# A second layer whose first four heads' keys and queries are made in place, with low parts on GpSimd and other products between the maxima

## The chip, the cores and the metric

The program runs on the 8 cores of one Trainium2 chip. Two cores share a sequence of 1024 tokens; in the second layer each works for its own half of the queries. The metric is the device time of the slowest core in microseconds (us).

## What is computed

Two layers, each "normalise, then add attention and a feed-forward part". The first has 8 pairs of heads of 64 and a feed-forward part in FP4 steps; the change touches it only with a few small operations. The second, cut to what matters:

```
xn = layernorm(x)
q, k, v = xn @ w.T + b          # 16 heads of 8
bias = rel_bias[bucket(j - i)]  # changes within 128 positions, constant beyond
out = softmax(q k / sqrt(8) + bias) v  @ wo.T + bo
h   = gelu(xn @ ternary(W1).T + b1)
x   = x + out + h @ ternary(W2).T + b2
```

## The kernel before

**Score rows.** A head has only 8 rows of keys, so the kernel packs more into one product: for each head the 8 rows of the key's high part and the 8 of its low part (what rounding to the reduced 32-bit format leaves), each against high and low query rows, 32 rows in all; then 8 rows of steps (a constant bias by block of keys) against 8 "hot" rows, then one row of ones against a shift. That is 41 rows. `ks_all` and `qs_all` hold them at partition 0 and 64 (index `a`, so two heads stand side by side), for four groups `z` of four heads and, in each, two halves. So a head's rows have to move from the 8 partitions where the projection leaves them to others.

**How they move.** The second layer begins after a barrier of all engines. VectorE normalises (`xn_new`), TensorE transposes, ScalarE and VectorE make `xnT` (own half first). TensorE projects keys ("K", two halves), queries ("Q") and values ("V"), then the feed-forward part's first product ("up"). ScalarE writes the rounded high parts (`k_out[0]`, `q_out[0]`, signalled by `hi_set`), VectorE the low ones in `rest` (`lo_done`). SP saves both for the first four heads to DRAM (`save`, L1233) and loads them back repeated and in place (`spread`, L1220). ScalarE's DMA queue saves the other twelve heads (L1433); SP's loads of these come last. The fixed rows (`hot_rows`, `step_rows`, `one_row`) are loaded by SP as soon as the layer begins.

**Maxima, then shifts.** For a group `z`, TensorE makes 16 score units (`m_score`, two heads by 128 queries by 512 keys, with a product that adds the band of the bias); VectorE takes each unit's row maximum (`m_max`, L1497). `nm_out` takes the minimum of halves, `nm_transpose` turns it (L1332), a copy and two small DMAs by SP (L1255) put it into the 41st row of `qs_all`. Then `score` (L1340, L1346) makes the transposed scores of the group, ScalarE takes their exponentials into `pT` (L1448), `attend` (L1357) multiplies with the values. In the loop over `z` the score units of group `z + 1` lie between the transposed products of `z`. Ahead of the loop stand the 16 units of group 0, and the feed-forward part's second product (`down`, L1306), two before `nm_transpose(0)` and two behind it.

**What sets the order.** Each engine's order is written by hand. PSUM places come from a ring of three (`slot`): task number `n` in the list `tasks` takes place `n % 3`; `ring_claim` waits until the task three before it is `freeing`. TensorE can't start a task until then, nor anything behind it.

## Time and profile before

| | us |
|---|---|
| median of 3 runs | 554.21 |
| lowest and highest | 552.35, 560.35 |
| the profiled execution | 553.0 |
| its span, core 5 (slowest) | 551.2 |
| spans of the 8 cores | 543.7 to 551.2 |
| TensorE busy | 489.0 |
| VectorE, ScalarE, GpSimd busy | 340.8, 308.7, 93.6 |

The time of a run counts the slowest core, from launch to end; the span is counted from the first instruction of that core to its last, so the profiled execution is 1.8 us longer than its span. All times in rows are us from the start of the span. A row of a stretch gives its bounds and length, the busy time of TensorE's products, its weight loads, VectorE, ScalarE and GpSimd (with the number of instructions), TensorE's granted clock (1.00 is 2.4 GHz, 0.50 is 1.2), the DMA engines' share and what they moved. A busy time says how long an engine worked in a stretch, and not that it set the end of it.

### The profile page before, as it was taken

How to read it: one execution, taken by the hardware profiler on the slowest of the kernel's cores; microseconds unless marked ns; L12 is line 12 of the kernel's file. 1: busy time of each engine (PE TensorE's matmuls, PEld its weight loads, DVE VectorE, ACT ScalarE, POOL GpSimd, SP SyncE). 2: the span in 40 equal slices, each digit the busy share in tenths (PEclk: the TensorE clock that was granted, in tenths of full speed). 3: DMA queues.
4: the chain of work that ended last, by engine and by line, in shares of the span. 5: the costliest groups of instructions: out<-in, count | busy, mean ns of one | idle time of the engine just before them, and what ended most of it. 6: DMA issues, size and time to landing. Idle time of an engine off the chain costs nothing. (4 is left out here: it accounts for less than half of the span.)

```text
span 551.2 us, 9203 instructions; the slowest of 8 cores (543.7 to 551.2 us)
## 1 busy us (share of the span) xinstructions
PE 489.0 (89%) x3629; PEld 329.2 (60%) x3629; DVE 340.8 (62%) x522; ACT 308.7 (56%) x617; POOL 93.6 (17%) x100
## 2 busy tenths in 40 slices
PE   2699798999998999999999999984379999999995
PEld 1356676786686687687687787762126534345342
DVE  3459856757738758668677766835167856837300
ACT  1558466857745766756757747533400464554683
POOL 1014425201701703012030030306000000000000
PEclk9959899999998999999999999996855999999999
DMA  7613001400300200300300303844695000000000
GB/s 216 160 13 78 1 1 25 103 1 2 77 1 1 77 2 1 77 2 1 78 1 0 77 2 50 203 108 57 175 131 62 1 1 1 1 2 0 2 1 19
DMA packets 25666, 25.00 MB, mean 45 GB/s; under 512 B 11020, under 2 KB 21168, under 8 KB 25496
## 3 DMA queue, kind: packets, MB, share of 16 engines
q1 hardware_dynamic: 24988, 22.94, 19.8%
q10 hardware_dynamic: 636, 1.48, 0.9%
q8 instruction: 29, 0.48, 0.4%
q14 instruction: 13, 0.11, 0.1%
HBM read 13.23 MB, written 2.76 MB: 29 GB/s over the span
## 5 line engine op out<-in xcount | busy, mean ns | idle before, releaser
L597 PE MATMUL slot<-k_st,q_st 128*128 128x512 f32 (+3 forms) x384 | 110.2, 407 | 4.7 <-DMA k_st<-k_st 4.0
L1448 ACT ACTIVATE pT<-slot 128x1024 f32<-128x1024 f32 x64 | 64.0, 1026 | 77.7 <-PE slot L1346 69.8
L766 ACT ACTIVATE prob<-slot,negmax 128x1024 f32<-128x1024 f32 (+7 forms) x128 | 94.4, 743 | 19.0 <-DVE negmax L925 12.8
L1497 DVE TENSOR_REDUCE nm_half<-slot 128x2 f32<-128x1024 f32 x64 | 75.0, 1220 | 40.6 <-PE slot L1326 36.7
L923 DVE TENSOR_REDUCE negmax<-slot 128x1 f32<-128x1024 f32 (+3 forms) x64 | 65.4, 1022 | 50.1 <-PE slot L599 49.5
L778 ACT ACTIVATE probT<-slot 128x512 f32<-128x512 f32 (+2 forms) x112 | 59.2, 545 | 61.8 <-PE slot L613 61.3
L613 PE MATMUL slot<-ident,prob 128*128 128x128 f32 x576 | 84.4, 281 | 8.5 <-ACT xqT L802 3.2
L597 PEld LDWEIGHTS slot<-k_st,q_st 128*128 128x128 f32 x384 | 65.3, 198 | 28.4 <-issue 19.6
L630 PE MATMUL yspace<-probT,v_sb 128*64 128x128 f32 x1152 | 77.5, 279 | 2.4 <-DVE y_sb L951 2.4
L613 PEld LDWEIGHTS slot<-ident,prob 128*128 128x128 f32 x576 | 64.2, 145 | 15.5 <-ACT r_sb L817 5.0
L630 PEld LDWEIGHTS yspace<-probT,v_sb 128*64 128x64 f32 x1152 | 62.1, 137 | 13.4 <-issue 10.5
L1321 PE MATMUL slot<-ks_all,qs_all 40*128 40x512 f32 x128 | 35.3, 557 | 13.1 <-DMA qs_all<-q_rows 12.3
L925 DVE TENSOR_REDUCE negmax<-slot 128x2 f32<-128x256 f32 (+3 forms) x32 | 25.9, 809 | 26.3 <-PE slot L599 26.1
L532 POOL TENSOR_TENSOR he<-hu,gu 128x352 f32<-128x352 f32 x8 | 7.5, 935 | 164.6 <-DVE hu L976 164.6
L935 DVE COPY probT<-slot 128x512 f32<-128x512 f32 (+1 forms) x48 | 31.6, 659 | 6.1 <-PE slot L613 5.9
L1357 PE MATMUL yspace<-pT,v_all 128*32 128x512 f32 x256 | 34.1, 604 | 0.8 <-ACT pT L1448 0.8
L1321 PEld LDWEIGHTS slot<-ks_all,qs_all 40*128 40x128 f32 x128 | 13.5, 208 | 32.5 <-DMA qs_all<-q_rows 13.2
L1340 PE MATMUL slot<-qs_all,ks_all 41*128 41x512 f32 x128 | 29.9, 479 | 3.0 <-DVE nm_half L1497 2.5
L599 PE MATMUL slot<-causal,identb 128*128 128x128 bf16 x128 | 30.3, 237 | 0.0
L1346 PE MATMUL slot<-band,flip 128*128 128x240 f32 (+2 forms) x160 | 27.7, 295 | 0.0
L1346 PEld LDWEIGHTS slot<-band,flip 128*128 128x128 f32 x160 | 20.9, 189 | 10.9 <-issue 10.9
L766 ACT ACTIVATION_READ_ACCUMULATOR prob<-slot,negmax 128x1 f32 x128 | 26.4, 206 | 0.0
(211 smaller groups left out, 615.0 us busy)
## 6 DMA issues: line engine op xcount, KB each, us to landing
...
ks_all<-k_rows SPq DMA_DIRECT2D x4, 384.0 KB, 11.8
...
k_rows<-k_out ACTq DMA_DIRECT2D x2, 384.0 KB
qs_all<-q_rows SPq DMA_DIRECT2D x4, 192.0 KB, 18.0
q_rows<-q_out ACTq DMA_DIRECT2D x3, 192.0 KB
```

The source lines that it names most:

```text
L597: nc.tensor.matmul(ps[:, base + o:base + o + m], q_st[it % 2][a][:, i * P:(i + 1) * P], k_st[it % 2][a][r][:, o:o + m], start=(r == 0), st ...
L613: last = nc.tensor.transpose(ps[:, x0:x0 + P], prob_at(k)[:, a, c:c + P], ident[:, :])
L630: last = nc.tensor.matmul(ybank[a * HS:(a + 1) * HS, q], v_sb[it % 2][:, kt, a * HS:(a + 1) * HS], probT_at(k)[:, a, kt * P:(kt + 1) * P], ...
L766: op = nc.scalar.activation(prob_at(k)[:, a, 0:w], at_slot(task)[:, base:base + w], ACT.Exp, bias=negmax[:, pos, a:a + 1], accum_out=sums[ ...
L778: frees(nc.scalar.activation(probT_at(k)[:, heads[0]:heads[-1] + 1, o:e], src, ACT.Copy), task)
L923: nc.vector.tensor_reduce(negmax[:, pos, a:a + 1], at_slot(task)[:, 0:w], AX.X, ALU.max, negate=True).then_inc(neg_ready, 1)
L935: frees(nc.vector.tensor_copy(probT_at(k)[:, heads[0], o:e], at_slot(task)[:, 0:e - o]), task)
L1321: last = nc.tensor.matmul(ps[:, a * BANK:(a + 1) * BANK], qs_all[own, z, p, i * P:(i + 1) * P], ks_all[own, z, p, h * BANK:(h + 1) * BANK] ...
L1346: last = nc.tensor.matmul(ps[:, a * BANK + o:a * BANK + o + w], turning[:, :], band[:, 4 * z + 2 * hp + a, k, x:x + w], start=False, stop= ...
L1357: last = nc.tensor.matmul(ymain[32 * j:32 * j + 32, :], v_all[:, kt, 4 * z + j, :], pT[j // 2][kt % PT_DEEP][:, j % 2, :], start=(kt == 0) ...
L1448: freeing(nc.scalar.activation(pT[hp][kt % PT_DEEP][:, :, :], ring(("x", z, n))[:, :].rearrange("p (j t) -> p j t", t=BANK), ACT.Exp), ("x ...
L1497: freeing(nc.vector.tensor_reduce(nm_half[:, h, :, p * QT + i], ring(("m", z, u))[:, :].rearrange("p (a t) -> p a t", t=BANK), AX.X, ALU.m ...
```

## The change

Group 0 no longer goes through DRAM. `w_own` holds, for each of its two halves, the query and key weights with each head's 8 columns repeated four times and zeros elsewhere, so that one projection leaves a head's 32 rows in place. Rows of the fixed kind, and the biases, come from a tile that ScalarE begins (`q_begun`, `k_begun`: the negated bias in rows of low parts, 0 elsewhere) and into which SP loads fixed rows. VectorE ends the rows with two operations (`own_part`): the first writes `product x less + begun`, rounded, where `less` is -1 in rows of low parts and 0 elsewhere; the second adds `product + bias`. So rows of high parts hold the rounded value and rows of low parts what rounding left. `less`, `b_own` and `start_at` are made once in the first layer, the biases loaded there by eight small DMAs.

The other twelve heads go the old way, but: ScalarE reads each projection twice (rounded, and whole into `k_x`, `q_x`) and frees the ring place; GpSimd subtracts; SP does all saves. The values are copied by ScalarE and get their bias from GpSimd (`v_biased`). "V", "up" and "down" move in between the score units of group 0; `nm_transpose(0)` follows all of them. The fixed rows of groups 1 to 3 are loaded after those of group 0.

```diff
+    sp.wait_ge(own_clear, 1)
+    with nc.allow_non_contiguous_dma(reason="a bias to one value a partition, once"):
+        for m, b in enumerate((bq1, bk1)):
+            for a in range(2):
+                for g in range(2):
+                    o = (2 * g + a) * HD1
+                    sp.dma_start(b_own[a * HALF:a * HALF + 4 * HD1, m, g:g + 1],
+                                 b[o:o + HD1].unsqueeze(1).unsqueeze(0).broadcast_to([4, HD1, 1])).then_inc(own_in, 16)
...
+        if k == 13:
+            dve.wait_ge(own_in, 16 * 8)
+            nc.vector.tensor_scalar(b_own[:, 0, :], b_own[:, 0, :], HD1 ** -0.5, None, ALU.mult).then_inc(start_set, 1)
+            halves = ident[:, :].rearrange("p (a x) -> p a x", a=2)
+            nc.vector.tensor_reduce(less[:, 0:1], halves[:, :, HD1:3 * HD1], AX.XY, ALU.add, negate=True).then_inc(less_set, 1)
+            nc.vector.tensor_reduce(less[:, 1:2], ident[:, :].rearrange("p (a n x) -> p a n x", a=2, n=4)[:, :, 0:2, HD1:2 * HD1], AX.XYZ, ALU.add,
+                                    negate=True).then_inc(less_set, 1)
+            dve.wait_ge(start_set, 1)
+            dve.wait_ge(less_set, 2)
+            for m in range(2):
+                nc.vector.tensor_scalar(start_at[:, m, :], b_own[:, m, :], less[:, m:m + 1], None, ALU.mult).then_inc(start_set, 1)
...
-tasks = ["T", ("K", 0), ("K", 1), "Q", "V"] + [("up", f) for f in range(0, FC, 2)] + [("m", 0, u) for u in range(MU)]
+tasks = ["T", ("q own", 0), ("k own", 0), ("q own", 1), ("K", 0), ("k own", 1), ("K", 1), "Q", ("m", 0, 0), ("m", 0, 1), "V", ("m", 0, 2), ("m", 0, 3), ("up", 0),
+         ("m", 0, 4), ("m", 0, 5), ("up", 2)] + [("m", 0, u) for u in range(6, MU)]
...
+    def fixed(q_rows_of, k_rows_of, heads, signals):
+        pieces = step_rows.rearrange("(h m) r t -> m r h t", m=2)
+        for a in range(2):
+            o = a * HALF + 4 * HD1
+            sp.dma_start(q_rows_of(o, STEPS), hot_rows.unsqueeze(1).broadcast_to([STEPS, heads.stop - heads.start, NQ])).then_inc(signals[0], 16)
+        sp.wait_ge(started, 4)
+        for a in range(2):
+            o = a * HALF + 4 * HD1
+            sp.dma_start(k_rows_of(o, STEPS), pieces[a][:, heads, :]).then_inc(signals[1], 16)
+            o = a * HALF + SHIFT
+            sp.dma_start(k_rows_of(o, 1).rearrange("r h (c t) -> r (h c) t", t=NQ),
+                         one_row.unsqueeze(1).broadcast_to([1, 2 * (heads.stop - heads.start), NQ])).then_inc(signals[1], 16)
+    sp.wait_ge(started, 2)
+    fixed(lambda o, n: q_begun[o:o + n, :, :], lambda o, n: k_begun[o:o + n, :, :], slice(0, 2), (hot_in, steps_in))
+    fixed(lambda o, n: qs_all[o:o + n, 1:QUADS, :, :].rearrange("r g h t -> r (g h) t").bitcast(F32),
+          lambda o, n: ks_all[o:o + n, 1:QUADS, :, :].rearrange("r g h t -> r (g h) t").bitcast(F32), slice(2, 2 * QUADS), (fixed_in, fixed_in))
...
+    def save(rows, r, part, saved):
+        sp.dma_start(rows[4:HEADS, r], part[4 * HD1:C, :].bitcast(F32)).then_inc(saved, 16)
...
     sp.wait_ge(hi_set, 2)
-    save(k_rows, 0, k_out[0], 0, 1, keys_saved)
+    save(k_rows, 0, k_out[0], keys_saved)
     sp.wait_ge(lo_done, 2)
-    save(k_rows, 1, k_out[1], 0, 1, keys_saved)
+    save(k_rows, 1, k_out[1], keys_saved)
     sp.wait_ge(hi_set, 3)
-    save(q_rows, 0, q_out[0], 0, 1, queries_saved)
-    save(q_rows, 2, q_out[0], 0, 1, queries_saved)
+    save(q_rows, 0, q_out[0], queries_saved)
+    save(q_rows, 2, q_out[0], queries_saved)
     sp.wait_ge(lo_done, 3)
-    save(q_rows, 1, q_out[1], 0, 1, queries_saved)
-    for n, (g0, g1) in enumerate(((0, 1), (1, QUADS))):
-        sp.wait_ge(qk_saved[n][0], 32)
-        spread(ks_all, k_rows, (0, 0), g0, g1)
-        sp.wait_ge(qk_saved[n][1], 48)
-        spread(qs_all, q_rows, (0, 1), g0, g1)
+    save(q_rows, 1, q_out[1], queries_saved)
+    sp.wait_ge(keys_saved, 32)
+    spread(ks_all, k_rows, (0, 0))
+    sp.wait_ge(queries_saved, 48)
+    spread(qs_all, q_rows, (0, 1))
+    sp.wait_ge(hot_in, 16 * 2)
+    sp.wait_ge(steps_in, 16 * 4)
     sp.wait_ge(fixed_in, 16 * 6)
...
+    nc.gpsimd.memset(w_own[:, :, :, :], 0.0).then_inc(w_clear, 1)
+    pool.wait_ge(w_clear, 1)
+    for m in range(2):
+        for g in range(2):
+            dst = w_own[:, m, g, :].rearrange("c (a n d) -> c a n d", a=2, d=HD1)[:, :, 0:4, :]
+            src = w4T[:, m, 2 * g * HD1:2 * (g + 1) * HD1].rearrange("c (a d) -> c a d", a=2)
+            nc.gpsimd.tensor_copy(dst, src.unsqueeze(2).broadcast_to([C, 2, 4, HD1])).then_inc(w_set, 1)
...
+    for task, x, (hi, lo), o in ((("K", 0), k_x, k_out, 0), (("K", 1), k_x, k_out, BANK), ("Q", q_x, q_out, 0)):
+        ring_freed(pool, task)
+        nc.gpsimd.tensor_tensor(lo[:, o:o + BANK], x[:, o:o + BANK], hi[:, o:o + BANK].bitcast(F32), ALU.subtract).then_inc(lo_done, 1)
+    ring_freed(pool, "V")
+    nc.gpsimd.tensor_tensor(v_all[:, :, :, 0:HD1], v_all[:, :, :, 0:HD1],
+                            bv_row[:, :].rearrange("p (j d) -> p j d", d=HD1).unsqueeze(1).broadcast_to([P, TPB, HEADS, HD1]), ALU.add).then_inc(v_biased, 1)
+    pool.wait_ge(v_biased, 1)
...
+    def own_queries(g):
+        ps = ring_claim(pe, ("q own", g))
+        filling(nc.tensor.matmul(ps[:, 0:NQ], w_own[:, 0, g, :], xnT[:, 0:NQ], start=True, stop=True), ("q own", g))
+    def own_keys(g):
+        ps = ring_claim(pe, ("k own", g))
+        for h in range(2):
+            pe.wait_ge(xnT_set, h + 1)
+            last = nc.tensor.matmul(ps[:, h * BANK:(h + 1) * BANK], w_own[:, 1, g, :], xnT[:, h * BANK:(h + 1) * BANK], start=True, stop=True)
+        filling(last, ("k own", g))
+    def others_keys(h):
         ps = ring_claim(pe, ("K", h))
         filling(nc.tensor.matmul(ps[:, 0:BANK], w4T[:, 1, :], xnT[:, h * BANK:(h + 1) * BANK], start=True, stop=True), ("K", h))
-    ps = ring_claim(pe, "Q")
...
-            pe.wait_ge(qk_in[int(z > 0)], 16 * LOADS)
+            if z:
+                pe.wait_ge(qk_in, 16 * LOADS)
             pe.wait_ge(band_in, 16 * 4)
-            pe.wait_ge(fixed_in, 16 * 6)
+            if z:
+                pe.wait_ge(fixed_in, 16 * 6)
+        if z == 0 and u % (2 * QT) == 0:
+            pe.wait_ge(first_set, 2 * (p + 1))
...
+    pe.wait_ge(w_set, 4)
+    pe.wait_ge(xnT_set, 1)
+    own_queries(0)
+    own_keys(0)
+    own_queries(1)
+    others_keys(0)
+    own_keys(1)
+    others_keys(1)
+    others_queries()
     for u in range(MU):
         m_score(0, u)
-    for t in range(QT // 2):
-        down(t)
+        if u == 1:
+            values()
+        elif u in (3, 5):
+            up(u - 3)
+        elif u in DOWN_AFTER:
+            down(DOWN_AFTER.index(u))
     nm_transpose(0)
-    for t in range(QT // 2, QT):
-        down(t)
...
-                    ring_freed(pe, "V")
+                    pe.wait_ge(v_biased, 1)
...
+    def start(m, dst, n):
+        for g in range(2):
+            nc.scalar.activation(dst[:, g, :], x_tok[:, :, :].rearrange("p t c -> p (t c)")[:, 0:n], ACT.Identity, scale=0.0,
+                                 bias=start_at[:, m, g:g + 1]).then_inc(started, 1)
+    start(0, q_begun, NQ)
     act.wait_ge(std_ready, 1)
     act.wait_ge(moment1, 2)
     nc.scalar.activation(std2[:, :], moments[:, :, 1], ACT.Sqrt, bias=eps_col[:, 0:1]).then_inc(std_ready, 1)
+    start(1, k_begun, T)
...
+    def both(task, m, hi, x, o):
+        ring_filled(act, task)
+        nc.scalar.activation(hi[:, o:o + BANK], ring(task)[:, 0:BANK], ACT.Identity, bias=bqk[:, m:m + 1]).then_inc(hi_set, 1)
+        freeing(nc.scalar.activation(x[:, o:o + BANK], ring(task)[:, 0:BANK], ACT.Identity, bias=bqk[:, m:m + 1]), task)
     for h in range(2):
-        ring_filled(act, ("K", h))
-        nc.scalar.activation(k_out[0][:, h * BANK:(h + 1) * BANK], ring(("K", h))[:, 0:BANK], ACT.Identity, bias=bqk[:, 1:2]).then_inc(hi_set, 1)
-    ring_filled(act, "Q")
-    nc.scalar.activation(q_out[0][:, :], ring("Q")[:, 0:NQ], ACT.Identity, bias=bqk[:, 0:1]).then_inc(hi_set, 1)
+        both(("K", h), 1, k_out[0], k_x, h * BANK)
+    both("Q", 0, q_out[0], q_x, 0)
+    ring_filled(act, "V")
+    act.wait_ge(v_set, 2)
+    freeing(nc.scalar.activation(v_all[:, :, :, 0:HD1], ring("V")[:, :].rearrange("p (t j d) -> p t j d", j=HEADS, d=HD1), ACT.Copy), "V")
     for f in range(0, FC, 2):
         ring_filled(act, ("up", f))
         for n in range(2):
...
         freeing(op, ("up", f))
-    act.wait_ge(lo_done, 3)
-    for rows, r, part, saved in ((k_rows, 0, k_out[0], 0), (k_rows, 1, k_out[1], 0), (q_rows, 0, q_out[0], 1), (q_rows, 2, q_out[0], 1), (q_rows, 1, q_out[1], 1)):
-        act.dma_start(rows[4:HEADS, r], part[4 * HD1:C, :].bitcast(F32)).then_inc(qk_saved[1][saved], 16)
...
     dve.wait_ge(xnT_set, 2)
     freeing(dve.engine_nop(), "T")
-    def rest(n, m, hi, lo, task, o):
-        dve.wait_ge(hi_set, n + 1)
-        cols = slice(o, o + BANK)
-        nc.vector.scalar_tensor_tensor(lo[:, cols], ring(task)[:, 0:BANK], bqk[:, m:m + 1], hi[:, cols].bitcast(F32), ALU.add, ALU.subtract).then_inc(lo_done, 1)
-        dve.wait_ge(lo_done, n + 1)
-        freeing(dve.engine_nop(), task)
-    for h in range(2):
-        rest(h, 1, *k_out, ("K", h), h * BANK)
-    rest(2, 0, *q_out, "Q", 0)
-    ring_filled(dve, "V")
-    dve.wait_ge(v_set, 2)
-    freeing(nc.vector.tensor_tensor(v_all[:, :, :, 0:HD1], ring("V")[:, :].rearrange("p (t j d) -> p t j d", j=HEADS, d=HD1),
-                                    bv_row[:, :].rearrange("p (j d) -> p j d", d=HD1).unsqueeze(1).broadcast_to([P, TPB, HEADS, HD1]), ALU.add), "V")
+    def own_part(kind, m, g):
+        dst, n = ((qs_all, NQ), (ks_all, T))[m]
+        rows, ps, begun = dst[:, 0, g, :], ring((kind, g))[:, 0:n], (q_begun, k_begun)[m]
+        ring_filled(dve, (kind, g))
+        nc.vector.scalar_tensor_tensor(rows, ps, less[:, m:m + 1], begun[:, g, :], ALU.mult, ALU.add).then_inc(first_step, 1)
+        dve.wait_ge(first_step, 2 * g + m + 1)
+        nc.vector.scalar_tensor_tensor(rows, ps, b_own[:, m, g:g + 1], rows.bitcast(F32), ALU.add, ALU.add).then_inc(first_set, 1)
+        dve.wait_ge(first_set, 2 * g + m + 1)
+        freeing(dve.engine_nop(), (kind, g))
+    def own_parts(g):
+        dve.wait_ge(hot_in, 16 * 2)
+        own_part("q own", 0, g)
+        dve.wait_ge(steps_in, 16 * 4)
+        own_part("k own", 1, g)
+    own_parts(0)
+    own_parts(1)
     def m_max(z, u):
```

How this stands on TensorE, from the second layer's first transposes to the first score units; before (L1283 transposes, L1288 and L1290 keys and queries, L1293 values, L1299 up, L1321 and L1326 score units):

```order
L1288 MATMUL slot<-xnT,w4T 128x512 x2
L1290 MATMUL slot<-xnT,w4T 128x512
L1293 MATMUL slot<-w4T,xnT 128x128 x8
L1299 MATMUL slot<-xnT,W1T 128x512 x4
L1321 MATMUL slot<-ks_all,qs_all 128x512 x2
L1326 MATMUL slot<-bandT,flipb 128x128 x2
L1321 MATMUL slot<-ks_all,qs_all 128x512 x2
L1326 MATMUL slot<-bandT,flipb 128x112 x2
```

and now (L1361 and L1367 the products with `w_own`, L1371 and L1375 the other heads' keys and queries, L1413 and L1418 score units, L1380 values):

```order
L1361 MATMUL slot<-xnT,w_own 128x512
L1367 MATMUL slot<-xnT,w_own 128x512 x2
L1361 MATMUL slot<-xnT,w_own 128x512
L1371 MATMUL slot<-xnT,w4T 128x512
L1367 MATMUL slot<-xnT,w_own 128x512 x2
L1371 MATMUL slot<-xnT,w4T 128x512
L1375 MATMUL slot<-xnT,w4T 128x512
L1413 MATMUL slot<-ks_all,qs_all 128x512 x2
L1418 MATMUL slot<-bandT,flipb 128x128 x2
L1413 MATMUL slot<-ks_all,qs_all 128x512 x2
L1418 MATMUL slot<-bandT,flipb 128x112 x2
L1380 MATMUL slot<-w4T,xnT 128x128 x8
```

Values and "up" stood ahead of the first score unit and now stand behind the second and later ones; six products with `w_own` came in ahead.

VectorE, from the end of `xnT` to the first maximum; before (ISA is an instruction that only signals that a place is free):

```order
L1483 SCALAR_TENSOR_TENSOR k_out<-slot,bqk,k_out 128x512
L1485 ISA
L1483 SCALAR_TENSOR_TENSOR k_out<-slot,bqk,k_out 128x512
L1485 ISA
L1483 SCALAR_TENSOR_TENSOR q_out<-slot,bqk,q_out 128x512
L1485 ISA
L1491 TENSOR_TENSOR v_all<-slot,bv_row 128x128x8
L1497 TENSOR_REDUCE nm_half<-slot 128x2 x16
```

and now:

```order
L1599 SCALAR_TENSOR_TENSOR qs_all<-slot,less,q_begun 128x512
L1601 SCALAR_TENSOR_TENSOR qs_all<-slot,b_own,qs_all 128x512
L1603 ISA
L1599 SCALAR_TENSOR_TENSOR ks_all<-slot,less,k_begun 128x1024
L1601 SCALAR_TENSOR_TENSOR ks_all<-slot,b_own,ks_all 128x1024
L1603 ISA
L1599 SCALAR_TENSOR_TENSOR qs_all<-slot,less,q_begun 128x512
L1601 SCALAR_TENSOR_TENSOR qs_all<-slot,b_own,qs_all 128x512
L1603 ISA
L1599 SCALAR_TENSOR_TENSOR ks_all<-slot,less,k_begun 128x1024
L1601 SCALAR_TENSOR_TENSOR ks_all<-slot,b_own,ks_all 128x1024
L1603 ISA
```

Three low parts and the value sum left the queue; eight operations on group 0's rows, four of them 1024 wide, stand there ahead of the 16 maxima.

SP, from the end of the fixed rows to the shifts; before:

```order
L1224 DMA qs_all<-hot_rows 8x8x512
L1226 DMA ks_all<-step_rows 8x8x1024
L1229 DMA ks_all<-one_row 1x16x512
L1233 DMA k_rows<-k_out 4x8x1024 x2
L1233 DMA q_rows<-q_out 4x8x512 x3
L1220 DMA ks_all<-k_rows 16x2x1024 x4
L1220 DMA qs_all<-q_rows 16x2x512 x4
L1220 DMA ks_all<-k_rows 16x6x1024 x4
L1220 DMA qs_all<-q_rows 16x6x512 x4
```

and now:

```order
L1272 DMA ks_all<-step_rows 8x6x1024
L1274 DMA ks_all<-one_row 1x12x512
L1282 DMA k_rows<-k_out 12x8x1024 x2
L1282 DMA q_rows<-q_out 12x8x512 x3
L1290 DMA ks_all<-k_rows 16x6x1024 x4
L1290 DMA qs_all<-q_rows 16x6x512 x4
```

The loads for group 0 are gone, and the saves are of twelve heads, all on this queue.

## Rows read from the trace of the kernel before

**Rows 1.** The page's first line: span and slowest core.
```profile
span 551.2 us, 9203 instructions; the slowest of 8 cores (543.7 to 551.2 us)
```

**Rows 2.** Stretches, core 5: length, five engines busy, clock, DMA share, GB/s.
```profile
372.90:381.34 8.44, 2.23 (x8) 1.43 (x8) 6.01 (x27) 3.01 (x5) 8.20 (x5) 0.57 0.48 61
...
390.86:403.18 12.32, 0.00 (x1) 0.00 (x1) 0.00 (x0) 2.55 (x3) 0.00 (x0) 0.65 0.78 214
403.18:420.03 16.85, 16.06 (x53) 5.89 (x53) 15.69 (x14) 0.00 (x0) 0.00 (x0) 0.50 1.04 116
...
426.39:551.20 124.81, 115.42 (x732) 52.49 (x731) 61.76 (x64) 66.52 (x69) 0.00 (x0) 1.00 0.01 3
```

**Rows 3.** Chain that ended last, in order: start, length, what.
```profile
386.32 4.83 DMA k_rows<-k_out
...
398.24 4.89 DMA qs_all<-q_rows
```

**Rows 4.** Timeline of VectorE: start, us, operation, count, idle time before.
```profile
380.54 1.41 DVE L1475 SCALAR_TENSOR_TENSOR xnT<-slot,late,of_late 128x512 f32<-128x512 f32 x2 [1.93 <-ACT of_late L1419]
384.18 0.75 DVE L1483 SCALAR_TENSOR_TENSOR k_out<-slot,bqk,k_out 128x512 fp32r<-128x512 f32 x1 [2.23 <-ACT k_out L1422]
...
387.46 1.22 DVE L1491 TENSOR_TENSOR v_all<-slot,bv_row 128x1024 f32<-128x1024 f32 x1 [0.31 <-PE slot L1293]
404.34 18.19 DVE L1497 TENSOR_REDUCE nm_half<-slot 128x2 f32<-128x1024 f32 x16 [15.65 <-PE slot L1326]
```

**Rows 5.** Timelines of ScalarE and GpSimd.
```profile
375.31 0.30 ACT L1415 ACTIVATE std<-moments,eps_col 128x8 f32<-128x8 f32 x1 [0.96 <-DVE moments L1463]
379.82 1.27 ACT L1419 ACTIVATE of_late<-slot,late 128x512 f32<-128x512 f32 x2 [4.20 <-PE slot L1283]
383.46 0.69 ACT L1422 ACTIVATE k_out<-slot,bqk 128x512 fp32r<-128x512 f32 x1 [2.37 <-PE slot L1288]
...
381.46 1.27 POOL L1274 TENSOR_TENSOR x_own<-part,bsum 128x512 f32<-128x512 f32 x1
```

**Rows 6.** Timeline of TensorE.
```profile
381.34 3.44 PE L1288 MATMUL slot<-xnT,w4T 128*128 128x512 f32 x4 [1.56 <-DVE xnT L1475]
...
385.47 1.95 PE L1293 MATMUL slot<-w4T,xnT 128*128 128x128 f32 x16
...
420.03 3.78 PE L1306 MATMUL yspace<-W2T,h_sb 128*128 128x128 f32 x16
...
427.04 0.51 PE L1321 MATMUL slot<-ks_all,qs_all 40*128 40x512 f32 x2
...
427.68 0.51 PE L1340 MATMUL slot<-qs_all,ks_all 41*128 41x512 f32 x2
...
428.75 0.50 PE L1321 MATMUL slot<-ks_all,qs_all 40*128 40x512 f32 x2
...
429.18 0.38 PE L1326 MATMUL slot<-bandT,flipb 128*128 128x240 bf16 x2
```

**Rows 7.** By stretch as rows 2; the first of core 5, the others of core 0.
```profile
384.00:386.00 2.00, 2.00 (x9) 1.22 (x8) 1.21 (x2) 1.16 (x3) 0.00 (x0) 0.92 0.51 53
...
382.00:387.00 5.00, 4.63 (x6) 2.05 (x7) 1.82 (x4) 1.49 (x3) 1.67 (x2) 0.50 0.55 63
...
393.00:397.00 4.00, 0.00 (x0) 0.00 (x0) 0.00 (x0) 1.26 (x2) 0.00 (x0) 1.00 0.94 210
```

**Rows 8.** Timeline of SP's DMA issues.
```profile
394.66 4.37 SPq L1220 DMA_DIRECT2D qs_all<-q_rows  x4
399.16 1.76 SPq L1220 DMA_DIRECT2D ks_all<-k_rows  x4
...
424.42 1.34 SPq L1255 DMA_DIRECT2D qs_all<-nmT  x2
```

**Rows 9.** DMA issues by line: count, KB each, median us to landing.
```profile
ks_all<-k_rows SPq DMA_DIRECT2D x4, 384.0 KB, 11.8
...
qs_all<-q_rows SPq DMA_DIRECT2D x4, 192.0 KB, 18.0
```

65 lines of the change are left out of this document (40 added, 25 removed).

## The prediction

> **What bounds the kernel now.** I read the page first: a span of 551.2 us on core 5, the slowest [rows 1]. Then busy time by stage. The second layer's long loop over heads (426.39 to the end) keeps TensorE busy 115.42 of 124.81 us at full clock. Ahead of it TensorE does nothing from 390.86 to 403.18, and then works 16.85 us at a granted clock of 0.50, the lower level of 1.2 GHz [rows 2]. The chain of work that ended last says what it waits for: a save of the keys' low parts to DRAM (4.83 us from issue to landing), issues on SP, then the last load of the queries' rows (4.89) [rows 3]. VectorE takes the idle time up: it ends its value copy at 388.68 and starts its first score maximum at 404.34; its 16 maxima then run back to back in 18.19 us, 1.137 each [rows 4]. So the stage from 381.34 to the first transposed score product at 427.68 is idle 12.3, maxima 18.2, a TensorE tail of down products, and little else. Only that stage is touched in any size; beyond 427.68 the order of work is the old one.
>
> **The first heads' round trip goes.** The twelve microseconds go with it, but VectorE now makes the rows. An operation with two tensors and a scalar on 512 columns takes 0.75 [rows 4]. On 1024 columns I estimate 1.29: the nearest row is the sum into v_all, 1024 wide, with 1.22 [rows 4]; twice 0.75, 1.50, is the bound above. Each group of two head pairs needs 2 x 0.75 and 2 x 1.29, with small gaps 4.2 us; both groups 8.4, all ahead of the first maximum in VectorE's queue. Taken away there are three low parts (3 x 0.75) and the value sum (1.22).
>
> Start: ScalarE gets two writes of 512 columns in the 0.96 that it sat idle before the square root at 375.31, from 374.35. At 0.69 for the first and 0.58 for a second behind it (1.27 for two) [rows 5] they end at 375.65: everything behind slips by about 0.35. The 1024-column writes (about 2.0 us) end near 378.0, before the transposes are full (380.1; now ScalarE reads them from 379.82).
>
> TensorE: a product over 128 rows and 512 columns costs 1.72 at half clock (3.44 for two, of two instructions each) [rows 6], so 0.86 at full. With the first query product at 381.7: filled 383.4; first keys (two products, the second at full clock if the clock comes back 2.9 us after work begins, as on core 5, where it is 0.92 in 384 to 386 [rows 7]) 386.0; second queries 386.9. VectorE: queries 383.55 to 385.15, keys 386.1 to 388.75, queries to 390.4. The second keys need the ring slot that the first keys leave, 388.8: TensorE 388.9 to 390.6, VectorE 390.7 to 393.35. The ring slot of the first score product is the same one, so it starts at 393.45 and the first maximum at 394.2 instead of 404.34: 10.1 us earlier. If the clock returns only after 5 us, as on core 0 [rows 7], it is 0.9 less. The fixed rows (hot, step, one) for these heads wait for ScalarE; SP issues the last at about 380, 208 KB at the 61 GB/s of such rows [rows 2] is 3.4 us: landed by 383.5, needed at 386. SP's wait for ScalarE holds only the other fixed rows (624 KB, in by 391) and the saves, which start at 392. GpSimd makes `w_own` first, one fill of 512 and four small copies: under 4 us by the 1.27 of a sum over 512 [rows 5], so by 377, needed at 381.7; its sums then end by 386.5 instead of 382.73, its first low part is due at 389.2.
>
> **The maxima stage.** Into it go the values (1.95, of which 0.16 lies over the next start, so 1.79 [rows 6]), two "up" pairs (1.72 each) and four down products. Two downs (16 instructions) took 3.78 at half clock [rows 6]; at full that is 0.95 each. Score units cost 0.64 with a band of 112 or 128 (from 427.04 to the next start, 427.68) and 0.80 with one of 240 (428.75 to 429.56) [rows 6]; without a band 0.43, an estimate from the two products. All at full clock: 16 units about 10.3, others 9.0, together 19.3 beside VectorE's 18.2. Walked through the three slots: maxima 0 and 1 run 394.2 to 396.5; the values hold TensorE to 396.55, so maximum 2 starts at 397.4; up 0 makes 0.5 of idle, up 2 makes 0.85; both wait for ScalarE, which must free the values' place (one copy, 1.0 us or little more) and up's (two of 0.69); from unit 6 (403.5) on, VectorE is never short of more than 0.1. Last maximum ends near 415.0, where it was 422.53: 7.6 earlier. The bubbles of 2.3 us are what interleaving costs, and the down products that used to stand behind the maxima no longer do.
>
> **What is late next.** The first transposed product needs the shifts: minimum, transpose, copy and a DMA. Before, that DMA was issued at 424.42 and TensorE went on at 427.68 without a wait behind the downs and two units [rows 6, 8]: it lands in 3.3 or less. Copy at 416.0, issue 416.1, landing by 419.4, perhaps two us sooner. Before, the second pair of downs covered this.
>
> Ahead of it stand the score units of the next heads, which need the other twelve heads' rows through DRAM. These are untouched in size: 4 x 384 KB of keys and 4 x 192 KB of queries, 2304 KB [rows 9]. They moved at 116 GB/s with all DMA engines busy (share 1.04) [rows 2]: 19.9 us. Before, SP issued them from 399.16 [rows 8], and at this rate they were in by about 420. When can SP issue them now? Keys' second half: product 390.6 to 391.45, two reads by ScalarE of 0.69 each to 392.8, GpSimd's difference of 1.27 [rows 5] to 394.15, save issued. I add the 4.83 of [rows 3]; the save is three times larger, but the line has no other loads on it, so I keep 3.5 to 5: issue at 397.7 to 399.2. Queries' saves, out at 396.8, land by 401, while the keys still have ten microseconds to move. So the rows are in at 417.6 to 419.1, some two us before the old time: SP's queue and GpSimd are slow enough that the twelve heads hardly come sooner. Then two units of 0.64 and the transposed product at 418.9 to 420.4.
>
> Both ends meet: the first transposed product at **419.9**, 7.8 us before 427.68. The rest costs nothing: GpSimd adds the value bias to v_all by 401 (first used at 428), five small operations of VectorE and eight small loads in layer one lie in idle stretches (at worst some 1.3 us, if the five hold a maximum up there), and the saves move from ScalarE's queue to SP's, where nothing is queued behind them but the loads that need them.
>
> **The skill against the row.** GpSimd's sum at 381.46 (1.27) began while VectorE's two operations of 380.54 ran; these took 1.41 together, no more than two of the 0.75 that one took with GpSimd idle [rows 5, 4]; so I charge nothing for the three low parts on GpSimd. The Trainium skill, "Perfetto Trace Analysis", section Optimizing Scalar/DVE Operations, says the two share a port into SBUF, so that moving work between them might not help; this trace does not show it for these shapes, and I price it as a rival.
>
> **The sum.** Core 5 stands for all: the same stage is in each, and core 5 is the last. The profiled execution took 553.0 us for its span of 551.2. Less 7.8 it is 545.2. The median of the runs is 554.21, 1.2 above; forecast **546.4 us**, 1.4% less.
>
> **Rivals.**
> 1. *Half clock.* The new stage leaves TensorE idle twice for about 1.1 us (387.8 and 392.3) and starts with short products. For it: from 403.18 to 420.03 TensorE was busy 16.06 of 16.85 us and yet stayed at 0.50 [rows 2]: once low, such a stage doesn't lift it. Against it: on core 0 the clock stayed at 1.00 through 4 us of no work, and rose after 5 us of nearly steady work [rows 7]; the new holes are far shorter. Price: the first products end at 397.2, the stage is TensorE's own (16.1 + 3.6 + 7.0 + 7.5 = 34.2), 431.4, then the transpose and two units at half clock: 433.9, which is 6.2 later than now: 560.6, slower. It decides from where more than about half of the stage (14 of 26 us lost) runs low. Chance 0.10.
> 2. *Rows late.* GpSimd slower on the low parts, or three-times-larger saves on one queue taking 1.2 us of issue each: keys' loads from 402, rows in at 422, product at 423.4, gain 4.3: 549.9. Chance 0.15. For it: SP's issues stretched to 4.37 us for four when the line was full [rows 8].
> 3. *Shared port.* Each low part holds VectorE for its 1.27: maxima end at 418.8, shifts land by 423.2, gain 4.5: 549.7. Chance 0.04. The Trainium skill page above is where this comes from.
> 4. *Rows early.* Without the first heads' loads beside them the rows land by 416.5; then the units end at 417.8 and the shifts land by 419.4; I take the middle, 418.7, gain 9.0: 545.2. Chance 0.13.
> The forecast has 0.56, and 0.02 is left for layer one losing something.
>
> **Numbers.** A difference of 2% (11 us) is about what a measurement of this kernel can tell from none; my gain stays under it in every case, and passes it only if two errors add up. The range 543.5 to 553.5 holds the forecast with its own 6.5 to 9 us, rivals 2 to 4 and a spread of the median; it leaves out the half clock. Faster by over 2%: 0.07; within 2%: 0.91; slower by over 2%: 0.02 (the half clock gives 1.1%).
>
> **What would show it.** Right: no idle time of TensorE over 2 us between the first products and the loop; first maximum near 394; granted clock 1.00 through the maxima stage; last maximum near 415; the units of the next heads waiting 1 to 4 us (from 415.6) for a load of qs_all or ks_all, at 100% DMA share. Wrong: 0.50 in the stage, GpSimd operations much over 1.3 us, keys' loads issued after 400, or a first maximum past 397 for want of the fixed rows.

## The result: slower, by the clock of the loop

The changed kernel took 573.44 us (median of four runs, 570.64 to 581.71), the kernel before 553.56 on the same chip: ratio 1.032, 95% interval 1.016 to 1.047. It is slower, though whether by more than 2% is open. The forecast was 546.4, and the range ended at 553.5. Medians here are of all runs, while ratios and their intervals leave out the runs that a slow state of the chip lengthened (over 1.5% above the fastest, or with one die behind the other).

The first rows of the page after answer to [rows 1]; PEclk is TensorE's granted clock in 40 slices of the span, in tenths.

```profile
span 572.5 us, 9265 instructions; the slowest of 8 cores (550.3 to 572.5 us)
...
PE   3699789999998999999999999758969999999995
...
PEclk9899889999998999999999999958965555899999
```

The cores end 22 us apart, where they were 7.5 apart before. The slice row shows why: behind slice 30 of core 2, the slowest here, TensorE is busy nine tenths and more at half its clock. The same by stretch of core 2, columns as in [rows 2] (length, busy TensorE, weight loads, VectorE, ScalarE, GpSimd, clock, DMA share, GB/s):

```profile
394.34:417.06 22.72, 19.76 (x104) 11.87 (x104) 18.47 (x16) 6.12 (x7) 3.42 (x2) 0.92 0.92 160
417.06:422.38 5.32, 1.85 (x9) 0.70 (x9) 3.50 (x5) 0.00 (x0) 0.00 (x0) 0.71 0.04 8
422.38:440.00 17.62, 17.62 (x62) 8.86 (x62) 7.46 (x7) 5.12 (x5) 0.00 (x0) 0.50 0.00 0
440.00:490.00 50.00, 49.84 (x185) 21.14 (x187) 19.88 (x20) 16.49 (x17) 0.00 (x0) 0.50 0.00 1
490.00:500.00 10.00, 10.00 (x64) 4.12 (x56) 6.50 (x6) 4.27 (x5) 0.00 (x0) 0.95 0.00 0
422.38:572.50 150.12, 142.04 (x723) 62.99 (x723) 59.05 (x61) 66.72 (x69) 0.00 (x0) 0.77 0.01 3
```

The loop over groups, which the change does not touch, took 123.5 us from its first transposed product on core 5 before (124.81 from 426.39, at 1.00 [rows 2]) and takes 150.12 at a mean of 0.77. It begins at 0.50 and stays there for 68 us. Other cores are luckier: core 0 comes back between 436 and 440, and its loop takes 129.5.

```profile
420.84:436.00 15.16, 15.16 (x55) 8.15 (x56) 8.60 (x8) 4.85 (x5) 0.00 (x0) 0.50 0.00 0
436.00:440.00 4.00, 4.00 (x26) 1.65 (x18) 1.72 (x2) 1.29 (x2) 0.00 (x0) 0.86 0.00 0
440.00:550.30 110.30, 101.25 (x651) 45.17 (x649) 49.96 (x54) 60.36 (x63) 0.00 (x0) 1.00 0.01 3
```

What stands ahead of the loop is in TensorE's timeline (start, length, operation, count, idle before and what ended it), core 2; it answers to [rows 6]. L1393 is the last down product, L1413 a score unit, L1424 the transpose of the negated maxima, L1432 the first transposed product.

```profile
413.11 1.06 PE L1393 MATMUL yspace<-W2T,h_sb 128*128 128x128 f32 x8
414.10 0.49 PE L1413 MATMUL slot<-ks_all,qs_all 40*128 40x512 f32 x2
417.30 0.28 PE L1424 MATMUL yspace<-ident,nm 128*16 128x128 f32 x1 [2.70 <-DVE nm L1626]
418.42 0.50 PE L1413 MATMUL slot<-ks_all,qs_all 40*128 40x512 f32 x2 [0.85 <-DMA qs_all<-q_rows]
...
422.38 0.79 PE L1432 MATMUL slot<-qs_all,ks_all 41*128 41x512 f32 x2 [2.39 <-DMA qs_all<-nmT]
```

The last down product ends at 414.2. Then TensorE waits 2.70 for the last maximum, 0.85 for the others' rows and 2.39 for the shifts; the first unit still takes 0.50, the first transposed product 0.79, its length at the lower level. On other cores the wait for the rows alone is up to 5.79 (core 3). Before, the second block of 16 down products and the units behind it led into the loop [rows 6], and it began at 1.00. This row of the kernel before, core 5, stands between the two long ones of [rows 2]; TensorE has no hole in it:

```profile
420.00:426.39 6.39, 6.39 (x37) 6.17 (x35) 2.98 (x5) 0.00 (x0) 0.00 (x0) 0.59 0.10 13
```

The stage itself, as medians over the eight cores of each profiled run, from the same marks of the timelines:

| us | before | after | forecast |
|---|---|---|---|
| first op of the layer to first xnT | 7.64 | 8.93 | +0.35 |
| xnT to first maximum | 22.06 | 14.14 | 13.3 |
| first maximum to minimum nm | 18.33 | 22.74 | 20.9 |
| minimum nm to its transposed copy nmT | 1.38 | 0.55 | 0.8 |
| copy nmT to first transposed product | 2.98 | 5.83 | 3.9 |
| first op of the layer to first transposed product | 52.2 | 51.9 | 7.8 less |
| first transposed product to the end | 123.6 | 129.8 | unchanged |

So two things happened: of the 7.8 us a median of 0.2 was left at the door of the loop, and the loop lost clock: against the median before, 5.9 to 6.3 us on six cores, 13.5 on core 7 and 26.6 on core 2, which sets the time.

### The profile page after: what moved, and what is told of

It is laid out like the page before. It is cut to its first block and busy times, and to the rows that moved or that the text cites. A ratio compares the mean times of both kernels' runs of the same rounds, so it can differ in the third digit from the quotient of the medians.

```text
span 572.5 us, 9265 instructions; the slowest of 8 cores (550.3 to 572.5 us)
## 1 busy us (share of the span) xinstructions
PE 514.0 (90%) x3641; PEld 338.2 (59%) x3641; DVE 348.0 (61%) x531; ACT 314.6 (55%) x625; POOL 101.0 (18%) x110
## 3 DMA queue, kind: packets, MB, share of 16 engines
q1 hardware_dynamic: 25284, 23.07, 18.3%
## 5 line engine op out<-in xcount | busy, mean ns | idle before, releaser
L630 PE MATMUL slot<-ident,prob 128*128 128x128 f32 x576 | 83.0, 278 | 9.1 <-ACT r_sb L834 3.2
L630 PEld LDWEIGHTS slot<-ident,prob 128*128 128x128 f32 x576 | 62.9, 142 | 16.4 <-ACT r_sb L834 5.0
L1449 PE MATMUL yspace<-pT,v_all 128*32 128x512 f32 x256 | 41.7, 732 | 0.6 <-ACT pT L1561 0.6
L1413 PE MATMUL slot<-ks_all,qs_all 40*128 40x512 f32 x128 | 37.2, 590 | 2.3 <-DVEq L1603 1.2
L1432 PE MATMUL slot<-qs_all,ks_all 41*128 41x512 f32 x128 | 35.2, 563 | 4.2 <-DMA qs_all<-nmT 2.4
L1438 PEld LDWEIGHTS slot<-band,flip 128*128 128x128 f32 x160 | 26.9, 239 | 14.6 <-issue 14.6
L1438 PE MATMUL slot<-band,flip 128*128 128x240 f32 (+2 forms) x160 | 34.9, 351 | 0.0
L1432 PEld LDWEIGHTS slot<-qs_all,ks_all 41*128 41x128 f32 x128 | 13.9, 222 | 28.2 <-issue 18.1
L1413 PEld LDWEIGHTS slot<-ks_all,qs_all 40*128 40x128 f32 x128 | 14.1, 222 | 25.9 <-issue 20.5
## 6 DMA issues: line engine op xcount, KB each, us to landing
band<-x_vals SPq DMA_DIRECT2D x1, 2048.0 KB, 18.3
ks_all<-k_rows SPq DMA_DIRECT2D x4, 384.0 KB, 10.0
k_rows<-k_out SPq DMA_DIRECT2D x2, 384.0 KB
```

The source lines that it names most:

```text
L630: last = nc.tensor.transpose(ps[:, x0:x0 + P], prob_at(k)[:, a, c:c + P], ident[:, :])
L1413: last = nc.tensor.matmul(ps[:, a * BANK:(a + 1) * BANK], qs_all[own, z, p, i * P:(i + 1) * P], ks_all[own, z, p, h * BANK:(h + 1) * BANK] ...
L1432: last = nc.tensor.matmul(ps[:, a * BANK:(a + 1) * BANK], ks_all[own, z, hp, kt * P:(kt + 1) * P], qs_all[own, z, hp, :], start=True, stop ...
L1438: last = nc.tensor.matmul(ps[:, a * BANK + o:a * BANK + o + w], turning[:, :], band[:, 4 * z + 2 * hp + a, k, x:x + w], start=False, stop= ...
L1449: last = nc.tensor.matmul(ymain[32 * j:32 * j + 32, :], v_all[:, kt, 4 * z + j, :], pT[j // 2][kt % PT_DEEP][:, j % 2, :], start=(kt == 0) ...
```

## The experiments

Theory A: TensorE's waits ahead of the loop drop its clock, and the loop then runs low for long. The rivals: the order of the down products costs time of its own; the new rows or GpSimd's part disturb the loop; the density of work decides. In all kernels that say so, the unused products compute nothing that is read.

**The down products put back.** From the changed kernel, two ahead of the transpose and two behind:

```
-                    elif u in DOWN_AFTER:
-                        down(DOWN_AFTER.index(u))
+                for t in range(QT // 2):
+                    down(t)
                 nm_transpose(0)
+                for t in range(QT // 2, QT):
+                    down(t)
```

> The changed kernel with one edit: the four down products leave the maxima and stand again two ahead of the transposition of the maxima and two behind it, as in the kernel before. Theory A (TensorE's idle end of the stage lowers the clock, and the loop then runs its first 16 to 68 us at 0.50): TensorE waits less at the end, 1.9 us of work at full clock on each side of the transposition; the clock is 1.00 when the loop begins on most cores or comes back within a few us, the slowest core spans about 547 to 551, total 549 to 553, and no core stands out by 15 us. Theory B (the loop is slow because the other heads' rows or the shifts come late): nothing but the wait at its start changes, 570 to 574, with one core 15 us above the others. If the rest of the wait for the rows (2 to 6 us less 1.9) is enough to lower the clock, A gives something between.

Measured: 567.23 (559.4 to 574.7), ratio to before 1.017 (1.009 to 1.025), so above the 549 to 553 of theory A and between the two theories. The clock is at 0.50 for some 7 to 10 us among the maxima (score units there wait 0.2 to 0.4 us for VectorE), comes back to 1.00 under the down products on every core, and falls again on seven of the eight. Core 2, whose down products run from 417.10 to 422.7:

```profile
416.00:420.00 4.00, 4.00 (x17) 3.19 (x16) 3.78 (x5) 0.00 (x0) 0.00 (x0) 0.50 0.92 120
420.00:424.00 4.00, 4.00 (x30) 3.08 (x28) 1.49 (x3) 0.00 (x0) 0.00 (x0) 0.91 0.05 9
...
428.00:432.00 4.00, 4.00 (x15) 2.19 (x16) 2.49 (x3) 1.26 (x2) 0.00 (x0) 0.50 0.00 0
```

Behind the down products TensorE waited on these seven: 0.95 to 1.59 us for the shifts on three, 2.33 to 2.93 for the others' rows on four. Core 6 had no such wait, stayed at 1.00 and ended at 547.1; the others at 551.4 to 567.4. TensorE's timeline of core 2, with the wait between the two:

```profile
424.99 0.50 PE L1432 MATMUL slot<-qs_all,ks_all 41*128 41x512 f32 x2 [0.95 <-DMA qs_all<-nmT]
```

So the place of the down products is not what costs time by itself. Put back, they lift the clock, and the wait behind them, which the kernel before did not have, loses it again.

**Unused products in the waits.**

```
+                def fill(n):
+                    for _ in range(n):
+                        nc.tensor.matmul(misc[:, :], W1T[:, 0:P], xnT[:, 0:NQ], start=True, stop=True)
+                fill(3)
                 nm_transpose(0)
+                pe.wait_ge(misc_free, 1)
+                fill(4)
```

> The changed kernel, with seven products of 128 rows and 512 columns that nobody reads added on TensorE: three ahead of the transposition of the maxima (2.6 us at full clock, where it waits 2.7 for VectorE) and four behind it (3.4 us, where it waits 0.9 to 5.8 for the other heads' rows). They compute nothing that is used. Theory A: with nothing else changed the granted clock stays 1.00 into the loop, the loop's first 68 us run as before, total 545 to 550, 23 to 28 below the changed kernel. Theory B: added work can only cost, 572 to 576.

Measured: 566.46, ratio 1.024 (1.021 to 1.027), spans 545.1 to 564.5: the time missed the 545 to 550 of theory A, and hides a clean split. Five cores were at 1.00 from 404 on and ended at 545.1 to 549.9; cores 1, 2 and 5 fell at 422 to 426. TensorE's timeline of core 5, then of core 0:

```profile
415.48 3.70 PE L1480 MATMUL yspace<-xnT,W1T 128*128 128x512 f32 x8 [0.43 <-DVEq L1641]
420.35 0.51 PE L1413 MATMUL slot<-ks_all,qs_all 40*128 40x512 f32 x2 [1.17 <-DMA qs_all<-q_rows]
...
423.14 0.79 PE L1413 MATMUL slot<-ks_all,qs_all 40*128 40x512 f32 x2
```

```profile
415.81 3.70 PE L1480 MATMUL yspace<-xnT,W1T 128*128 128x512 f32 x8 [0.43 <-DVEq L1641]
419.44 0.51 PE L1413 MATMUL slot<-ks_all,qs_all 40*128 40x512 f32 x2
...
423.69 0.75 PE L1413 MATMUL slot<-ks_all,qs_all 40*128 40x512 f32 x4
```

The filler (L1480) ended too early for the rows on cores 1, 2 and 5 (waits of 0.95, 1.63 and 1.17 us) and not on the others (0 to 0.18). Exactly the three fell; their loops took 132.8 to 142.9 us, those of the five 124.0 to 124.4. The program and the rows' way are the same on all eight. The three differ in one thing more: their clock had not dipped among the maxima, so that stage took 21.2 us, where it took 22.7 to 22.8 on the five, and the filler behind it ended sooner. The run with all waits filled, below, parts the two: six of its cores took 21.2 there, had no wait and kept the clock. So it is the wait.

**The kernel before with its down products moved.** Nothing else of the change: all four ahead of its first score unit.

> The kernel before with one edit: all four down products stand ahead of the first score unit, where TensorE is idle for 12 us, so that nothing stands between the last score unit and the loop but the transposition. Its round trip of the first heads is untouched. A count of idle time says 3 to 4 us are won (the second pair of downs leaves the path to the loop; shifts then bind): about 550. Theory A: the clock is 0.50 when the loop begins, as in the changed kernel, and stays there 16 us or more: slower than the kernel before by 5 to 25 us, 558 to 578, one core standing out.

Measured: 567.12 (559.5 to 572.4), ratio 1.018 (1.009 to 1.027), within the 558 to 578 of theory A. The loop began as before (44.7 us behind the first xnT, 44.5 before), and the kernel lost 14 us by the medians, 10 by the ratio. Core 1 of it:

```profile
400.00:420.00 20.00, 16.32 (x53) 5.78 (x53) 18.43 (x18) 0.00 (x0) 0.00 (x0) 0.50 0.96 111
420.00:440.00 20.00, 19.31 (x68) 9.43 (x68) 10.45 (x10) 5.12 (x5) 0.00 (x0) 0.50 0.01 1
440.00:470.00 30.00, 29.83 (x115) 11.33 (x113) 10.10 (x10) 11.24 (x11) 0.00 (x0) 0.50 0.00 1
```

Without the down products between the maxima and the loop, the 0.50 of [rows 2] simply goes on into it, to 436 at the least; the loops took 129.4 to 143.5 us. That settles that neither the new rows nor GpSimd is needed for the loss.

**GpSimd behind the normalisation.** From the changed kernel, one wait:

```
+                pool.wait_ge(xn_set, 2)
                 nc.gpsimd.memset(v_all[:, :, :, :], 0.0)
```

> The changed kernel with one edit: GpSimd waits for VectorE's normalisation before it clears v_all (3.5 us) and makes its own sums. In the changed kernel the second of the eight normalising operations took 1.70 us and ended as GpSimd's clearing did. If GpSimd holds VectorE's two-operand operations within SBUF, the eight take 2.7 us or less instead of 3.86, and xnT starts 7.5 to 7.8 us after the layer's first operation instead of 8.93. If the long one has another cause, 8.9 stays. The total says little, as the loop's clock decides it.

Measured: 568.8 in one run; the start of the layer to the first xnT is 7.21 to 7.22 on all cores, where it was 8.93 (I had expected 7.5 to 7.8). VectorE and GpSimd on core 2, before, after, and with the wait:

```profile
372.59 2.72 DVE L1469 TENSOR_SCALAR xn_new<-x_tok,moments,rstd 128x128 f32<-128x128 f32 x8
...
369.56 3.52 POOL L1264 MEMSET v_all<- 128x4096 f32 x1 [15.40 <-POOLq L119]
```

```profile
374.30 3.86 DVE L1582 TENSOR_SCALAR xn_new<-x_tok,moments,rstd 128x128 f32<-128x128 f32 x8
...
372.40 3.52 POOL L1328 MEMSET v_all<- 128x4096 f32 x1
```

```profile
375.29 2.14 DVE L1583 TENSOR_SCALAR xn_new<-x_tok,moments,rstd 128x128 f32<-128x128 f32 x8
...
377.49 3.52 POOL L1329 MEMSET v_all<- 128x4096 f32 x1 [4.03 <-DVE xn_new L1583]
```

The eight operations take 2.14 us with GpSimd quiet, and 3.86 with its clearing of v_all beside them. One line's durations in the changed kernel, shortest, median and longest in ns, and the first of the eight alone:

```profile
L1582 DVE TENSOR_SCALAR xn_new<-x_tok,moments,rstd x8: 335/613/1702, 374.3 to 377.6; 128x128 f32<-128x128 f32 x8
...
374.30 1.70 DVE L1582 TENSOR_SCALAR xn_new<-x_tok,moments,rstd 128x128 f32<-128x128 f32 x1
```

The first took 1.70 us, to 376.00, while the clearing ran to 375.92. `w_own` (0.53 and 0.76 us) had pushed that clearing later, into VectorE's way; the kernel before, with 2.72 us for the eight, had had a smaller piece of it. The Trainium skill, "SBUF — State Buffer", section Who interferes with whom, has it that the two engines share one pair of ports as an exclusive lock, which some forms of VectorE's operations take, held for a whole instruction; the trace agrees, with 0.08 us between the two ends. Of the 1.7 us that the wait gives back, 1.36 is this operation (1.70 less 0.34); the rest lies in later ones of the eight, which ran beside GpSimd's next operations. My rival 3 put the lock on the low parts; it was on the clearing of v_all, which my sums do not name. The time did not improve: the loop lost its clock as before (cores 0, 2 and 5 until about 472).

**All waits filled**, with GpSimd's wait kept: three unused products ahead of the transpose, seven behind. Beside it the same without the seven, and a third with twelve products behind all waits only:

```
                             if z == 0:

                                 pe.wait_ge(v_biased, 1)
+                                fill(12)
                         score(z, n)
```

> The changed kernel with two edits: GpSimd clears the values' buffer only behind VectorE's second normalised half, and TensorE has three unused products ahead of the transpose of the negated maxima and seven behind it (about 6.1 us at full clock by 0.86 us for two, where the run before had four, 3.7 us); they write a bank that nothing reads then. Theory A (TensorE's clock falls in the waits of about 1 us and more ahead of the loop over the groups, and then stays at half for 16 to 68 us of full work): no core has such a wait left, every core enters the loop at 1.00 and keeps it, so that all eight end at 543 to 549 us and the slowest core's time is 546 to 550, below the kernel before (552.8) and 16 to 20 us below the run with four products behind. Rival B (the earlier start of the loop, or the low parts on GpSimd, lets the clock fall inside the loop itself): two or three cores still fall to 0.50 behind 425 and the time stays at 560 to 567. Rival C (the density of the work itself decides, and more filler makes it worse): all cores fall, over 570.

> As the run beside it, but without the seven products behind the transpose: only the wait for the maxima is filled, the wait for the others' rows and the shifts, some 3 to 6 us, is left. Theory A: it is the last wait ahead of the loop that decides, so nearly all cores (6 to 8) enter the loop at 0.50, as in the changed kernel, and the time is 560 to 575. If the wait for the maxima were the one that counts, most cores would keep 1.00 and the time would be under 552.

> The changed kernel with GpSimd's clearing of the values' buffer behind VectorE's second normalised half, and twelve unused products right behind the wait for the shifts, ahead of the first transposed score product: dense work over all rows of the array, 5.2 us at full clock and 10.3 at half, in the place of the 6.4 us of down products and others with which the kernel before enters its loop. All waits stay. Theory A in its strong form (dense work of some 6 to 10 us lifts the clock again): the clock falls in the wait and comes up during the products, all cores run the loop at 1.00 and end at about 545.5 plus 5.2 to 10.3 us, 551 to 556. If dense work does not lift it (the low clock lasts 16 to 68 us whatever runs), the low cores stay low to 434 or later and the products come on top: 570 to 580.

Measured: 551.94, ratio 0.997 (0.995 to 0.999) for the first, with spans of 544.5 to 550.4 and every core's clock at 1.00 from 400 on to 480. The time I expected, 546 to 550, was 2 us too low, the spans 1.4. The loop of core 3, the slowest:

```profile
426.02:550.40 124.38, 115.02 (x725) 52.65 (x723) 60.59 (x63) 66.52 (x69) 0.00 (x0) 0.98 0.01 3
```

Without the seven (567.18 in the profiled run) all eight cores entered the loop at 0.50, as theory A said; the wait that counts is the last. With twelve behind the waits, 563.89, where I had 551 to 556: the twelve took 11.6 to 12.8 us, and I had counted 5.2 to 10.3, one instruction for each where it has two. There the clock had fallen in the wait and came back under the filler; core 1:

```profile
416.00:420.00 4.00, 0.00 (x0) 0.00 (x0) 0.19 (x1) 0.00 (x0) 0.00 (x0) 0.50 0.73 84
420.00:424.00 4.00, 3.59 (x10) 1.67 (x11) 2.36 (x2) 0.00 (x0) 0.00 (x0) 0.50 0.02 4
424.00:428.00 4.00, 4.00 (x10) 1.86 (x9) 0.00 (x0) 0.00 (x0) 0.00 (x0) 0.94 0.00 0
428.00:440.00 12.00, 11.75 (x46) 5.56 (x44) 3.92 (x4) 2.92 (x3) 0.00 (x0) 1.00 0.00 0
```

All eight cores did so, and seven loops took 123.3 to 123.5 us, the eighth 126.5. So the down products behind the maxima did two things in the kernel before: they filled a wait, and they lifted the clock for the loop. On all eight cores the clock was back 2 to 5 us behind the first unused product. In the loop itself, with TensorE as busy, cores that entered it low or fell at its door took 14 us at the least and 68 at the most; why is open, since no run here varied the loop's own work.

**The others' rows.** With the clock held the kernel was still no faster than before by more than 0.3%. The first transposed product stood 7.9 us behind the copy nmT, since the filler had to cover the rows' landing. SP's issues, changed kernel, core 2, answering to [rows 8]:

```profile
392.29 2.69 SPq L1282 DMA_DIRECT2D k_rows<-k_out  x2
395.02 3.24 SPq L1282 DMA_DIRECT2D q_rows<-q_out  x3
399.14 1.72 SPq L1290 DMA_DIRECT2D ks_all<-k_rows  x4
```

The loads go out 18.6 to 19.5 us behind the first xnT; [rows 4, 8] give 18.62 for core 5 before. The first heads' trip is gone, and yet they come no sooner: the others' keys stand in TensorE's order behind the first heads'. So I projected them first, and cut the filler to five, then three. A control keeps the old order with five:

```
                 own_queries(0)
+                others_keys(0)
                 own_keys(0)
-                own_queries(1)
-                others_keys(0)
+                others_keys(1)
+                own_queries(1)
                 own_keys(1)
-                others_keys(1)
                 others_queries()
```

> The run with filler over all waits, with two more edits: TensorE projects the other heads' keys ahead of the first heads' (order: first queries, others' keys first half, first keys, others' keys second half, second queries, second keys, others' queries), and five unused products behind the transpose in the place of seven (1.7 us less). Theory A, with the DMA line as the second bound (the others' rows take about 20 us from the first load and TensorE can't go on without them): the keys' second half is ready some 2 to 3 us earlier, so the loads are issued 2 to 3 us earlier from the normalisation, the first maximum comes 0.9 to 1.7 later, and the rows are in before the five products end: no wait over 0.5 us, all cores at 1.00, stage from first normalised transpose to first transposed product 43.4 to 44.5 us where it was 44.3; 550 to 552. If the saves' own issue or GpSimd sets the loads, they come no earlier, the wait returns on two or three cores, these fall to 0.50 and the time is 560 to 568.

> The control for the run beside it: filler over all waits, with five unused products behind the transpose in the place of seven, and the old order of projections. Without any filler the others' rows let the first transposed product start 4.8 to 8.1 us behind the copy of the maxima; five products cover 6.15. Theory A: cores with a wait under 0.5 us (five or so) keep 1.00 and end 1.7 us earlier, about 543 to 548; two or three have waits of 0.5 to 1.9 us and fall to 0.50, 552 to 565; the time 555 to 566. A rival by which the clock doesn't depend on these waits gives 550.

> The run with the other keys first, with three unused products behind the transpose in the place of five, 1.7 us less at full clock. There the DMA engines were through with the others' rows 0.3 us before (core 0) to 1.5 us behind (core 2) the copy of the maxima, and the first score unit of the next heads stood 4.9 us behind it. Theory A: with three products it stands 3.2 us behind the copy with no wait for rows; what is left is the shifts' own transfer, about 3.6 us behind its issue, of which 0 to 0.5 us is a wait too short to drop the clock: all cores at 1.00, each 1.5 us earlier, the time 549.5 to 551, ratio about 0.994. If waits return on some cores (over 0.9 us) they fall and the time is 555 or more.

| unused products behind | order | time | ratio | waits for rows |
|---|---|---|---|---|
| 7 | old | 551.94 | 0.997 (0.995 to 0.999) | none |
| 5 | old | 553.18 | 0.999 (0.996 to 1.001) | 1.36 and 0.44 on cores 5 and 6 |
| 5 | others' keys first | 552.06 | 0.997 (0.995 to 1.000) | none |
| 3 | others' keys first | 548.89 | 0.991 (0.988 to 0.994) | none |

In the control core 5's loop took 126.2 us and core 6's 126.6, both with a dip to 0.50 of some 7 us in it, and the expected 555 or more did not come: these falls were short. Core 5's began 7.8 us behind its wait and core 6's 39 us behind, so that neither is shown to come from it; core 1, which had no such wait, had a dip as well (125.0). So a wait of TensorE explains most falls at the loop's door in these runs, and not those inside it. With the others' keys first and five products the loads went out 16.3 to 16.7 us behind the first xnT on six cores and 15.3 on two, and the first transposed product came at 42.8 to 43.5, where 43.4 to 44.5 was expected; in the profiled run, what held the time at 552 was a dip inside the loop on core 6 (126.5 us, and its span of 551.1 is the longest by 2.9). Core 7 had one too (126.5). With three products the time came out 0.6 under what I expected, though not with all cores at 1.00. The last version, core 2, SP and then TensorE:

```profile
394.81 1.94 SPq L1290 DMA_DIRECT2D ks_all<-k_rows  x4
...
415.53 1.38 SPq L1312 DMA_DIRECT2D qs_all<-nmT  x2
```

```profile
415.55 2.84 PE L1481 MATMUL yspace<-xnT,W1T 128*128 128x512 f32 x6 [0.43 <-DVEq L1642]
418.32 0.50 PE L1414 MATMUL slot<-ks_all,qs_all 40*128 40x512 f32 x2
...
419.60 0.49 PE L1433 MATMUL slot<-qs_all,ks_all 41*128 41x512 f32 x2
```

No wait for rows is left on any core, and one of 0.25 for the shifts on core 0; the first transposed product stands 4.4 to 4.8 us behind the copy. Core 2 fell all the same, inside the loop:

```profile
426.00:432.00 6.00, 6.00 (x26) 2.92 (x24) 2.95 (x3) 2.05 (x2) 0.00 (x0) 0.50 0.00 0
```

Its last wait ahead of that was 0.20 us for VectorE; core 4 had 0.19 at the same place and stayed at 1.00. What brings on such a dip is open. Its price on core 2 is about 2 us (a loop of 126.3). This kernel beats the one before by 0.9% and, by the two ratios, the changed one by 4%.

## Why the prediction was wrong

**What bounds the kernel** was read rightly, but on core 5 alone. There the first xnT to the first transposed product took 47.14 us; the median of eight cores is 44.5. Ahead of its first maximum it lost 1.7 us more than the median. Of my 7.8 us, 2.6 were this core's own.

**Own rows** were right in every duration: 0.75 and 1.28 where I had 0.75 and 1.29, the first maximum 13.96 us behind xnT on core 5 for 13.3.

**The start** slips by 1.29, not 0.35: mostly the shared port, not ScalarE's writes. GpSimd's work was costed for when it ends, not for whom it meets.

**The maxima stage** took 21.2 us on three cores, near the 20.9 forecast, and 22.7 to 22.8 on five. The values tell the two apart: 2.01 us on the three (I had 1.95), 3.15 to 3.60 on the five, where the clock fell to 0.50 for them. Core 2, TensorE and then VectorE:

```profile
394.78 3.15 PE L1380 MATMUL slot<-w4T,xnT 128*128 128x128 f32 x16
```

```profile
399.10 2.36 DVE L1616 TENSOR_REDUCE nm_half<-slot 128x2 f32<-128x1024 f32 x2 [2.40 <-PE slot L1418]
```

So what rival 1 foresaw for this stage came to 1.6 us and no more. That the holes it named brought the fall on is not shown: no run took them out by themselves.

**What is late next** was underpriced. I had the keys' loads 16.8 to 18.3 us behind xnT; they were issued at 18.6 to 19.5. From there to the first unit it was 19.3 to 22.8 us, where I had 19.9 for the transfer (20.3 by its own rate, since the rows' 384.0 KB are 16x6x1024 elements of 4 bytes, so a KB is 1024 bytes; the forecast would move by 0.4 at most). And on core 2 the first transposed product came 4.40 us behind the shifts' issue at 417.98, where I took 3.3 as a bound. That is rival 2 in its mechanism, which I had at 0.15, though it put the loads as late as 402.

**The step that failed** is the end of the maxima stage in the prediction: "the down products that used to stand behind the maxima no longer do" stands there as a gain, and "the second pair of downs covered this" only as cover for a wait. I priced what TensorE would wait, and not what the wait does to the next 16 to 68 us. Rival 1 was this mechanism, put in the wrong place: I gave it the maxima stage and priced its 14 us there, and left the 124 us behind untouched. [Rows 2] had the warning on record: 16.06 of 16.85 us busy at 0.50, and 1.00 in the loop; between the two stood the down products of [rows 6], the very ones that the change moved. And what I held against rival 1, that core 0's clock stayed at 1.00 through 4 us of no work [rows 7], was read too short. The next 4 us of the same core, still idle:

```profile
396.00:400.00 4.00, 0.00 (x0) 0.00 (x0) 0.00 (x0) 0.44 (x1) 0.00 (x0) 0.72 0.83 279
```

The Trainium skill, "TensorE: Matmul & The Clock Gate", section HAM oscillation — how this bites in real kernels, tells of waits for DMA between bursts of products that drop the clock; the trace agrees in the fall. The same page of the Trainium skill, section Part 1: The HAM clock gate, says that activity releases the throttle; here, core 2 was busy 67.5 of 67.6 us behind 422.38 and stayed low, and the measurement decides.
